# A two-layer gated cross-attention kernel: exponentials by head on ScalarE, another order of fillers, and expert picks turned ahead of the gathers

## The chip, the cores and the metric

The kernel runs on one core of a Trainium2 chip. The metric is the device time of one launch in microseconds (us), as the median of several runs. The engines are TensorE (PE, with its weight loads as PEld), VectorE (DVE), ScalarE (ACT), GpSimd (POOL) and SyncE (SP), which issues the transfers.

## The reference, cut to what matters

```python
x = x + tanh(g_xattn[0]) * L0_xattn(layernorm(x), ctx_768, Wq, Wk, Wv, Wout, bout)   # x: 8 x 512 x 512
x = x + tanh(g_ffn[0]) * L0_ffn(layernorm(x), Wc, bc, W1, b1, W2, b2)
x = x + tanh(g_xattn[1]) * L1_xattn(...)
x = x + tanh(g_ffn[1]) * L1_ffn(...)

def L0_xattn(x, context, ...):                    # context: 8 x 77 x 384, 8 heads of 64
    sim = einsum('bihd,bjhd->bhij', q, k) * 64 ** -0.5
    attn = softmax(sim, axis=-1)                  # over the 77 keys
    return einsum('bhij,bjhd->bihd', attn, v).reshape(...) @ Wout + bout

def L0_ffn(x, ...):                               # groups of 32 tokens, 128 experts
    logits = einsum('bntd,des->bntes', grouped, Wc) + bc + tie
    perm = (logits == max(logits, over the group's tokens))
    inner = relu(einsum('bnesd,esdf->bnesf', einsum(grouped, perm), W1) + b1)
    ...
```

## The kernel before, in words

Only two of the program's stages are touched.

`heads_and_choose` is the first attention and the choice of the first expert layer. The 8 batches have 4 tiles of 128 tokens each (`n` is the tile's number, 0 to 31). Every engine has its instructions written out by hand in one order; semaphores tie them. For tile `n` the chain is: `sim(n)` on PE writes the scores of 8 heads (616 columns) into two banks, `p_sim`; DVE's `center(n)` takes each head's maximum and subtracts it; ACT's `exps(n)` is one exponential over 616 columns; DVE's `normalise(n)` sums, inverts and multiplies; PE's `probabilities(n)` turns the result; ACT's `picks_copied(n)` copies it to `prob_t`; PE's `attended(n)` multiplies by the values; ACT's `out_copied(n)` and DVE's `low_out(n)` split the result into a high and a low part; PE's `projected(n)` is 12 matmuls by Wout; DVE's `residual(n)` adds. Each is written one tile ahead of its use.

Between these links stand fillers, PE work for other batches: `rows(b+1, c)` (four turns of the normalised rows, bank "X"), `query(b+1, m)` (12 matmuls, "Q"), `values(b+1)` ("V"), `choice_rows(b-1, c)` ("G") and `choice_logits(b-1)` ("L"). They share two banks, `p_a`, in the order that `number` gives; each has its copy out of the bank on ACT, and rows have a second reader, `low_rows` on DVE. Before, the fillers of a batch's first tile are four `rows` and `query 0`, of the second `query 1` and `2`, of the third `query 3` and `values`, of the fourth the choice. The start of the stage turns the context ("C"), then makes the keys ("K") and the first batch's rows and queries.

`groups_inner` gathers each group's picked tokens by matmuls with one-hot `pick` (pass `c` of 4, batch `b` of 8: PE writes 4 banks, ACT copies two of them and DVE two), then runs W1 over the gathered rows. `pick` is `pick_t` turned by PE and copied by ACT; before, this is done batch by batch inside the first pass, `picks(b+1)` ahead of the gather of batch `b`, in the banks of the gather before.

Of the kernel before, what the change touches and what calls it, by code (L numbers as in the profile page):

```python
# [21 lines left out]
ALU, ACT, AX = mybir.AluOpType, mybir.ActivationFunctionType, mybir.AxisListType  # L22
# [96 lines left out]
def heads_and_choose(nc, k, a):  # L119
# [8 lines left out]
    with ExitStack() as cx:  # L128
# [11 lines left out]
        k_t, v_n = sb("k_t", [P, DC, B * M]), sb("v_n", [M, 2, D])  # L140
        peak, total, inv = sb("peak", [P, 2, 2, H // 2]), sb("total", [P, 2, H]), sb("inv", [P, 2, H])
        prob_t = sb("prob_t", [M, H, P])
        out_h, out_l = (sb(n, [P, DC, P], F32R) for n in ("out_h", "out_l"))
# [36 lines left out]

        numbered(*(("C", i) for i in range(CTX_TILES)), *(("K", i) for i in range(2 * DC)))
        numbered(*(("X", 0, c) for c in range(DC)), *(("Q", 0, m) for m in range(DC)), ("V", 0))
        for b in range(B):
            if b + 1 < B:
                numbered(*(("X", b + 1, c) for c in range(DC)), *(("Q", b + 1, m) for m in range(DC)), ("V", b + 1))
            if b:
                numbered(*(("G", b - 1, c) for c in range(DC)), ("L", b - 1))
# [60 lines left out]
        def _(act):  # L248
# [48 lines left out]
            copy(wq_h[:], wq[:], s_wh)  # L297
            for i in range(2 * DC):
                full("K", i)
                half = B // 2 * M  # L300
                copy(k_t[:, i // 2, i % 2 * half:(i % 2 + 1) * half], bank("K", i)[:, 0:half], s_ev)
            for c in range(DC):
                rows_high(0, c)
            act.wait_ge(s_w["wout"], 16)
# [4 lines left out]
            values(0)  # L309
            exps(0)  # L310
            for b in range(B):
                behind, n = b + 1 < B, TPB * b

                if behind:
                    rows_high(b + 1, 0)
                    rows_high(b + 1, 1)
                picks_copied(n)
                if behind:
                    rows_high(b + 1, 2)
                    rows_high(b + 1, 3)  # L320
                exps(n + 1)
                out_copied(n)
                if behind:
                    query(b + 1, 0)

                picks_copied(n + 1)
                exps(n + 2)
                if behind:
                    query(b + 1, 1)
                out_copied(n + 1)  # L330
                if behind:
                    query(b + 1, 2)

                picks_copied(n + 2)
                exps(n + 3)
                if behind:
                    query(b + 1, 3)
                if b:
                    choice_rows(b - 1)
                out_copied(n + 2)  # L340
                if behind:
                    values(b + 1)
# [16 lines left out]
        def _(v):  # L359
# [23 lines left out]
            def center(n):  # L383
                v.wait_ge(s_sim, n + 1)
                nc.vector.tensor_reduce(peak[:, n % 2], scores(), AX.X, ALU.max).then_inc(s_peak, 1)
                v.wait_ge(s_peak, n + 1)
                if n >= 2:
                    v.wait_ge(s_pt, n - 1)
# [63 lines left out]
            for b in range(B):  # L452
                behind, n = b + 1 < B, TPB * b

                if b >= 2:
                    logits(b - 2)
                if behind:
                    low_rows(b + 1, 0)
                    low_rows(b + 1, 1)
                center(n + 1)  # L460
                if b:
                    residual(n - 1)
                if behind:
                    low_rows(b + 1, 2)
                    low_rows(b + 1, 3)
                normalise(n + 1)
                low_out(n)
                if b:
# [31 lines left out]
        def _(pe):  # L500
# [116 lines left out]
            pe.wait_ge(s_ev, CTX_TILES)  # L617
            for i in range(2 * DC):
                keys(i)
            for c in range(DC):  # L620
                rows(0, c)
            pe.wait_ge(s_wl, 1)
            for m in range(DC):
                query(0, m)
            pe.wait_ge(s_w["wv"], 16)
            values(0)
            sim(0)
            pe.wait_ge(s_w["wc"], 32)
            for b in range(B):
                behind, n = b + 1 < B, TPB * b  # L630

                sim(n + 1)
                if behind:
                    rows(b + 1, 0)
                    rows(b + 1, 1)
                probabilities(n)
                if behind:
                    rows(b + 1, 2)
                    rows(b + 1, 3)
                attended(n)  # L640
                if behind:
                    query(b + 1, 0)
                if b == 0:
# [5 lines left out]
                if behind:  # L649
                    query(b + 1, 1)  # L650
                attended(n + 1)
                if behind:
                    query(b + 1, 2)
                projected(n + 1)
# [3 lines left out]
                if behind:  # L658
                    query(b + 1, 3)
                attended(n + 2)  # L660
                if behind:
                    values(b + 1)
                projected(n + 2)

                if behind:
                    sim(n + 4)
                if b:
                    choice_rows(b - 1, 0)
                    choice_rows(b - 1, 1)
                probabilities(n + 3)  # L670
                if b:
# [34 lines left out]
def groups_inner(nc, k, a):  # L706
# [4 lines left out]
    with ExitStack() as cx:  # L711
# [33 lines left out]
        def _(act):  # L745
            act.wait_ge(s_b1t, 1)
            nc.scalar.activation(b1[:], p_a[:, 0, 0:QUADS], ACT.Copy).then_inc(s_b1, 1)
            def picks(b):
                act.wait_ge(s_pt, b + 1)
                nc.scalar.activation(k.pick[:, TPB * b:TPB * (b + 1), :], p_a[:, BANKS * (b % 2), :].rearrange("p (t e) -> p t e", t=TPB),  # L750
                                     ACT.Copy).then_inc(s_pick, 1)

            picks(0)
            for c in range(DC):
                if c:
                    act.wait_ge(s_w1, SETS * c)
                for b in range(B):
                    if c == 0 and b + 1 < B:
                        picks(b + 1)
                    for q in (0, 1):  # L760
# [45 lines left out]
        def _(pe):  # L806
            mm = nc.tensor.matmul
            pe.wait_ge(s_b, 16 * SETS)
# [3 lines left out]
            def picks(b):  # L812
                if b >= 2:
                    for q in range(BANKS):
                        pe.wait_ge(s_ge[q], b - 1)
                for t in range(TPB):
                    tile = TPB * b + t
                    last = nc.tensor.transpose(p_a[:, BANKS * (b % 2), t * ES:(t + 1) * ES], k.pick_t[:, tile * P:(tile + 1) * P], k.ident[:])
                last.then_inc(s_pt, 1)

            picks(0)
            for c in range(DC):
                for b in range(B):
                    if c == 0:
                        if b + 1 < B:
                            picks(b + 1)
                        pe.wait_ge(s_pick, b + 1)
# [1352 lines left out]
```

## Time and profile before

| | |
|---|---|
| median of 3 runs | 3105.18 us (3102.59 to 3112.48) |
| the profiled execution | 3105.49 us, span of its trace 3103.8 us |
| PE, PEld busy | 2769.2 us (89%), 2248.1 us (72%) |
| DVE, ACT, POOL busy | 1620.5 us (52%), 880.7 us (28%), 673.3 us (22%) |
| mean granted clock of PE | 0.942 |

Busy PE time counts matmuls that overlap in the pipeline, so the starts of PE's rows say more than their sum. The touched stages take the first 600 us of the span or so; the rest of the program is not changed.

### The profile page before, as it was taken

The numbers are of one execution on the slowest core, as the hardware profiler recorded it, in microseconds if no ns is written. First come the engines' busy times: TensorE is split into PE (matmuls) and PEld (weight loads), VectorE is DVE, ScalarE is ACT, GpSimd is POOL, SyncE is SP. The second block draws the span as 40 slices with busy tenths as digits, with TensorE's granted clock in tenths as the row PEclk, the third lists the DMA queues.
The fourth block names the chain that finished last, engine by engine and source line by source line (L and its number), as shares of the span: only waits on it lengthen the run. The fifth ranks groups of instructions, "written<-read, shape, count | busy, mean of one in ns | idle before, by whom it ended". The sixth has DMA issues, their size and how long they took to land.

```text
span 3103.8 us, 43566 instructions
## 1 busy us (share of the span) xinstructions
PE 2769.2 (89%) x17091; PEld 2248.1 (72%) x17091; DVE 1620.5 (52%) x3008; ACT 880.7 (28%) x1658; POOL 673.3 (22%) x832
## 2 busy tenths in 40 slices
PE   6999976678799865999999999999999999999990
PEld 4676754555556544898798898898888898898880
DVE  3565646654537457635545535545545445446346
ACT  2333332355522221312212212212222222222115
POOL 2111100000023113123233233233233232222112
PEclk9999987899889887999999999999999999999995
DMA  5000002531201162312313323223213223223146
GB/s 178 1 1 1 1 1 46 83 56 29 65 3 60 42 237 62 95 24 60 97 28 72 85 35 74 76 44 76 68 43 85 58 49 85 51 45 99 18 126 226
DMA packets 289957, 200.83 MB, mean 65 GB/s; under 512 B 156437, under 2 KB 223845, under 8 KB 289765
## 3 DMA queue, kind: packets, MB, share of 16 engines
q1 hardware_dynamic: 267493, 155.26, 17.5%
q0 software_dynamic: 21568, 41.97, 7.5%
q8 instruction: 132, 2.16, 0.3%
q10 hardware_dynamic: 704, 0.95, 0.1%
q14 instruction: 60, 0.49, 0.1%
HBM read 143.04 MB, written 55.05 MB: 64 GB/s over the span
## 4 chain that ended last, share of the span: by engine, by line
PE 48%; DVE 6%; ACT 3%; issue 2%; DMA 1%; SPq 0%; POOL 0%; ACTq 0%; DVEq 0%; POOLq 0%
PE e_p_h L2063 8%; PE e_p_y L2080 8%; PE e_p_h L2065 8%; PE e_p_y L2082 8%; PE e_p_h L2064 8%; PE e_p_y L2081 8%; DVE e_w_tr L1906 1%; DVE e_w_l L1912 1%; DVE e_w_l L1913 1%; ACT e_hid L1856 1%; ACT e_w_h L1834 1%; DVE e_hid_h L1935 1%; DMA e_w_raw<-in_L_ffn_fc_w 1%; ACT e_p_y L1879 1%; ACT e_p_y L1886 1%
## 5 line engine op out<-in xcount | busy, mean ns | idle before, releaser
L2063 PE MATMUL e_p_h<-e_rows_h,e_w_h 128*128 128x384 f32 (+1 forms) x1536 | 546.4, 356 | 6.8 <-DVE e_rows_l L2031 4.0
L2065 PE MATMUL e_p_h<-e_rows_h,e_w_l 128*128 128x384 f32 (+1 forms) x1536 | 547.0, 356 | 0.0
L2064 PE MATMUL e_p_h<-e_rows_l,e_w_h 128*128 128x384 f32 (+1 forms) x1536 | 544.2, 354 | 0.0
L1935 DVE CAST e_hid_h<-e_hid 128x384 fp32r<-128x384 f32 (+1 forms) x384 | 149.9, 390 | 751.4 <-PE e_p_y L2082 548.0
L2080 PE MATMUL e_p_y<-e_w_h,e_hid_h 128*128 128x512 f32 x1280 | 506.6, 396 | 0.0
L2081 PE MATMUL e_p_y<-e_w_l,e_hid_h 128*128 128x512 f32 x1280 | 505.1, 395 | 0.0
L2082 PE MATMUL e_p_y<-e_w_h,e_hid_l 128*128 128x512 f32 x1280 | 505.1, 395 | 0.0
L1771 POOL DMA_INDIRECT e_got<-normed_rows,e_index x304 | 313.1, 1030 | 82.2 <-issue 77.8
L2063 PEld LDWEIGHTS e_p_h<-e_rows_h,e_w_h 128*128 128x128 f32 x1536 | 289.1, 188 | 43.5 <-DVE e_w_l L1913 6.5
L1856 ACT ACTIVATE e_hid<-e_p_h,e_b_rest 128x384 f32<-128x384 f32 x256 | 147.4, 576 | 590.3 <-PE e_p_h L2065 489.6
L2064 PEld LDWEIGHTS e_p_h<-e_rows_l,e_w_h 128*128 128x128 f32 x1536 | 289.0, 188 | 31.3
L1766 POOL TENSOR_TENSOR e_pool_gap<-ones 128x1 f32<-128x1 f32 x184 | 48.4, 265 | 1209.0 <-DVE e_y L1953 811.0
L2065 PEld LDWEIGHTS e_p_h<-e_rows_h,e_w_l 128*128 128x128 f32 x1536 | 288.8, 188 | 20.3
L2082 PEld LDWEIGHTS e_p_y<-e_w_h,e_hid_l 128*128 128x128 f32 x1280 | 240.1, 188 | 59.9
L2081 PEld LDWEIGHTS e_p_y<-e_w_l,e_hid_h 128*128 128x128 f32 x1280 | 239.8, 187 | 47.5
L2080 PEld LDWEIGHTS e_p_y<-e_w_h,e_hid_h 128*128 128x128 f32 x1280 | 240.0, 188 | 44.8
L1937 DVE TENSOR_TENSOR e_hid_l<-e_hid,e_hid_h 128x384 fp32r<-128x384 f32 (+1 forms) x384 | 232.0, 604 | 13.3
L1834 ACT ACTIVATE e_w_h<-e_w_tr 128x512 fp32r<-128x512 f32 x128 | 81.2, 635 | 518.1 <-DVE e_w_tr L1906 518.1
L1906 DVE STREAM_TRANSPOSE e_w_tr<-e_w_raw 128x512 f32<-128x512 f32 x128 | 140.4, 1096 | 6.8 <-DMA e_w_raw<-in_L_ffn_fc_w 3.7
L1779 POOL DMA_INDIRECT sum_rows<-e_y,e_index_y x80 | 133.4, 1667 | 31.2 <-issue 31.0
L1856 ACT ACTIVATE e_hid<-e_p_h,e_b_first 128x512 f32<-128x512 f32 x128 | 86.3, 674 | 108.0 <-PE e_p_h L2065 97.6
L1834 ACT ACTIVATE e_rows_h<-e_rows_tr 128x512 fp32r<-128x512 f32 x76 | 48.0, 632 | 224.6 <-DVE e_rows_tr L1919 224.6
(309 smaller groups left out, 3776.3 us busy)
## 6 DMA issues: line engine op xcount, KB each, us to landing
e_w_raw<-in_L_ffn_fc_w SPq DMA_DIRECT2D x512, 64.0 KB, 2.1
e_w_raw<-in_L_ffn_fc_w SPq DMA_DIRECT2D x128, 256.0 KB, 2.8
x_resident<-in_x SPq DMA_DIRECT2D x8, 1024.0 KB, 13.0
f_w<-in_L_ffn_W SPq DMA_DIRECT2D x32, 256.0 KB, 3.9
s_w<-in_L_ffn_W SPq DMA_DIRECT2D x128, 64.0 KB, 2.2
x_rows<-x_resident SPq DMA_DIRECT2D x8, 1024.0 KB, 4.3
normed_rows<-r_xn SPq DMA_DIRECT2D x8, 1024.0 KB, 4.5
sum_rows<-r_xn SPq DMA_DIRECT2D x8, 1024.0 KB, 6.6
```

The source lines that it names most:

```text
L1771: g.indirect_dma_start(got[:, n % 2, q * P:(q + 1) * P], None, row_parts, bass.IndirectOffsetOnAxis(ap=index[:, q, col:col + 1], axis=0)). ...
L1834: copy = lambda out, src, s: nc.scalar.activation(out, src, ACT.Copy).then_inc(s, 1)
L1856: nc.scalar.activation(hid[:, 0:w], p_h[:, i % (LOOK + 1), 0:w], ACT.Silu, bias=(b1_rest if blk else b1_first)[:, c:c + 1]).then_inc(s_sil ...
L1906: nc.vector.transpose(w1_tr[:].rearrange("p (b q j) -> p q b j", b=DC, q=4), w1_raw[:, c % 2, :].rearrange("p (q i b) -> p q b i", q=4, b= ...
L1935: nc.vector.tensor_copy(hid_h[:, bank, 0:w], hid[:, 0:w]).then_inc(s_hh, 1)
L1937: nc.vector.tensor_tensor(hid_l[:, bank, 0:w], hid[:, 0:w], hid_h[:, bank, 0:w].bitcast(F32), ALU.subtract).then_inc(s_hl, 1)
L2063: mm(o, hi, rows_h[:, b, cols], start=b == 0, stop=False)
L2064: mm(o, hi, rows_l[:, b, cols], start=False, stop=False)
L2065: last = mm(o, lo, rows_h[:, b, cols], start=False, stop=b == DC - 1)
L2080: mm(o, hid_h[:, i % 2, cols], w2_h[:, c, :], start=c == 0, stop=False)
L2081: mm(o, hid_h[:, i % 2, cols], w2_l[:, c, :], start=False, stop=False)
L2082: last = mm(o, hid_l[:, i % 2, cols], w2_h[:, c, :], start=False, stop=c == HC - 1)
```

## The change

The normal form of the softmax is kept. `center` now takes the maximum and multiplies the 128x8 peaks by -1; `exps` is eight exponentials of 77 columns, read from `p_sim`, with the negated peak as bias and a running sum (`accum_out`) that gives `total`; `normalise` loses its sum. `sim(n+1)` therefore waits for the exponentials of tile `n`, where it waited for the subtraction. The fillers get another order, on PE, ACT and DVE alike: `values` and the four `rows` in a batch's first tile, two queries each in the second and third. At the start, keys and rows alternate and ACT's wait for Wq stands behind the first two keys. In `groups_inner` all 32 tiles of `pick_t` are turned at the block's start, into all eight banks, and copied from there.

```diff
-        numbered(*(("X", 0, c) for c in range(DC)), *(("Q", 0, m) for m in range(DC)), ("V", 0))
+        for c in range(DC):
+            numbered(("K", DC + c), ("X", 0, c))
+        numbered(("V", 0), *(("Q", 0, m) for m in range(DC)))
...
             def exps(n):
                 act.wait_ge(s_sub, n + 1)
-                pr = prob[:, n % 2].rearrange("p a h m -> p (a h m)")
-                nc.scalar.activation(pr, pr, ACT.Exp).then_inc(s_exp, 1)
+                if n >= 2:
+                    act.wait_ge(s_pt, n - 1)
+                for h in range(H):
+                    last = nc.scalar.activation(prob[:, n % 2, h // 4, h % 4, :], p_sim[:, h // 4, h % 4 * M:(h % 4 + 1) * M], ACT.Exp,
+                                                scale=1.0, bias=minus_peak[:, n % 2, h:h + 1], accum_out=total[:, n % 2, h:h + 1])
+                last.then_inc(s_exp, 1)
...
-            act.wait_ge(s_w["wq"], 16)
             for i in range(CTX_TILES):
                 full("C", i)
...
+            keys(0)
+            keys(1)
+            act.wait_ge(s_w["wq"], 16)
+            copy(wq_h[:], wq[:], s_wh)
...
-                nc.vector.tensor_tensor(prob[:, n % 2], scores(), peak[:, n % 2].unsqueeze(3).broadcast_to([P, 2, H // 2, M]),
-                                        ALU.subtract).then_inc(s_sub, 1)
+                nc.vector.tensor_scalar(minus_peak[:, n % 2, :], peak[:, n % 2].rearrange("p a h -> p (a h)"), -1.0, None,
+                                        ALU.mult).then_inc(s_sub, 1)
...
-                nc.vector.tensor_reduce(total[:, n % 2, :], pr, AX.X, ALU.add).then_inc(s_sum, 1)
-                v.wait_ge(s_sum, n + 1)
...
             def sim(n):
                 b, t = n // TPB, n % TPB
                 if n:
-                    pe.wait_ge(s_sub, n)
+                    pe.wait_ge(s_exp, n)
...
-                if behind:
-                    sim(n + 4)
                 if b:
                     choice_rows(b - 1, 0)
                     choice_rows(b - 1, 1)
+                if behind:
+                    sim(n + 4)
                 probabilities(n + 3)
...
+            for b in range(B):
+                for t in range(TPB):
+                    tile = TPB * b + t
+                    last = nc.tensor.transpose(p_a[:, b, t * ES:(t + 1) * ES], k.pick_t[:, tile * P:(tile + 1) * P], k.ident[:])
+                last.then_inc(s_pt, 1)
             pe.wait_ge(s_b, 16 * SETS)
+            pe.wait_ge(s_pick, 1)
...
                     pe.wait_ge(s_xn, B * c + b + 1)
+                    if c == 0 and b < 2:
+                        pe.wait_ge(s_pick, BANKS * (b + 1))
```

On ACT, from the third tile of batch 1 to the first of batch 2, before. `h_v_n` is the copy of V, `h_g_xn_t` that of the turned choice rows, `h_prob_t` is `picks_copied`, `h_prob` is `exps`, `h_out_h` is `out_copied`, `h_xn_h` the rows' high part, `L271` `choice_rows`.

```order
L249 ACTIVATE h_q_t<-h_p_a 128x512
L271 ACTIVATE h_xn<-x_resident,h_g_shift,pick_rstd 128x512 x4
L249 ACTIVATE h_out_h<-h_p_out 128x512
L249 ACTIVATE h_v_n<-h_p_a 77x512
L249 ACTIVATE h_g_xn_t<-h_p_a 128x512 x2
L249 ACTIVATE h_prob_t<-h_p_pt 77x1024
L249 ACTIVATE h_g_xn_t<-h_p_a 128x512 x2
L282 ACTIVATE h_prob<-h_prob 128x616
L249 ACTIVATE h_out_h<-h_p_out 128x512
L249 ACTIVATE h_xn_h<-h_p_a 128x512 x2
L249 ACTIVATE h_prob_t<-h_p_pt 77x1024
```

The same place in the change.

```order
L252 ACTIVATE h_out_h<-h_p_out 128x512
L274 ACTIVATE h_xn<-x_resident,h_g_shift,pick_rstd 128x512 x4
L252 ACTIVATE h_q_t<-h_p_a 128x512
L252 ACTIVATE h_g_xn_t<-h_p_a 128x512 x2
L252 ACTIVATE h_prob_t<-h_p_pt 77x1024
L252 ACTIVATE h_g_xn_t<-h_p_a 128x512 x2
L287 ACTIVATE h_prob,h_total<-h_p_sim,h_minus_peak 128x77 x8
L252 ACTIVATE h_out_h<-h_p_out 128x512
L252 ACTIVATE h_v_n<-h_p_a 77x512
L287 ACTIVATE h_prob,h_total<-h_p_sim,h_minus_peak 128x77 x8
L252 ACTIVATE h_prob_t<-h_p_pt 77x1024
L252 ACTIVATE h_xn_h<-h_p_a 128x512 x2
```

In the third tile `out_copied` has moved ahead of the choice rows. In the first tile of a batch the copy of V and the next tile's eight exponentials have moved ahead of `picks_copied`, and the copies of the rows behind it. In the last tile the exponentials stand ahead of `out_copied`, as before.

On PE, the first pass of `groups_inner`: `L809` turns the bias, `L818` the picks, `L837` gathers, `L848` is W1. Before:

```order
L809 MATMUL f_p_a<-ident,f_b_n 128x32
L818 MATMUL f_p_a<-ident,pick_t 128x128 x8
L837 MATMUL f_p_a<-pick,f_xn 128x128 x16
L818 MATMUL f_p_a<-ident,pick_t 128x128 x4
L837 MATMUL f_p_a<-pick,f_xn 128x128 x16
```

And in the change:

```order
L819 MATMUL f_p_a<-ident,pick_t 128x128 x32
L823 MATMUL f_p_a<-ident,f_b_n 128x32
L838 MATMUL f_p_a<-pick,f_xn 128x128 x128
L849 MATMUL f_p_a<-f_rows,f_w 32x128 x128
```

The turns that stood between the gathers of the first pass now stand in one run ahead of the bias.

## Rows read from the trace of the kernel before

**Rows 1.** PE rows from the fifth to the last batch: start, duration (us), wait

```profile
307.63 1.12 PE L580 MATMUL h_p_sim<-h_k_t,h_q_t 64*128 64x77 f32 x16
...
358.09 1.12 PE L580 MATMUL h_p_sim<-h_k_t,h_q_t 64*128 64x77 f32 x16
...
365.29 0.47 PE L548 MATMUL h_p_a<-h_xn_h,h_wq_h 128*128 128x512 f32 x1 [1.74 <-DVE h_xn_l L381]
...
392.43 0.50 PE L608 MATMUL h_p_y<-h_wout_h,h_out_h 128*128 128x512 f32 x1 [0.95 <-DVE h_out_l L410]
...
395.43 1.12 PE L580 MATMUL h_p_sim<-h_k_t,h_q_t 64*128 64x77 f32 x16
...
398.29 1.04 PE L533 MATMUL h_p_a<-ident,h_xn 128*128 128x128 f32 x8
...
399.56 1.09 PE L600 MATMUL h_p_out<-h_prob_t,h_v_n 77*64 77x128 f32 x16 [0.24 <-ACT h_prob_t L249]
...
403.73 0.79 PE L608 MATMUL h_p_y<-h_wout_h,h_out_h 128*128 128x512 f32 x1
...
407.01 1.12 PE L580 MATMUL h_p_sim<-h_k_t,h_q_t 64*128 64x77 f32 x16
```

**Rows 2.** Two batches: busy time by engine, then PEclk, the granted clock

```profile
306.00:357.00 51.00, 47.86 (x306) 35.64 (x305) 30.92 (x59) 18.48 (x29) 8.39 (x12) 0.97 0.00 1
357.00:407.00 50.00, 46.88 (x307) 34.60 (x306) 26.04 (x45) 18.48 (x29) 6.29 (x9) 1.00 0.00 1
```

**Rows 3.** The start of the stage, in order of time

```profile
13.36 1.54 PE L520 MATMUL h_p_a<-ident,h_ctx 128*128 128x128 f32 x6 [13.36 <-DMA h_ctx<-in_ctx]
...
20.89 0.87 ACT L249 ACTIVATE h_ctx_t<-h_p_a 128x384 f32<-128x384 f32 x2 [16.02 <-DMA h_wq<-in_L_xattn_Wq]
...
24.27 15.07 PE L527 MATMUL h_p_a<-h_ctx_t,h_wk 128*128 128x308 f32 x48 [0.57 <-ACT h_ctx_t L249]
...
55.42 2.74 PE L556 MATMUL h_p_a<-h_wv,h_ctx_t 128*77 128x512 f32 x6
...
58.08 1.12 PE L580 MATMUL h_p_sim<-h_k_t,h_q_t 64*128 64x77 f32 x16
```

**Rows 4.** A group of ACT's rows: 77 columns with a bias; busy us, mean ns, idle before

```profile
L1116 ACT ACTIVATE c_qk<-c_p_a,c_bias 128x77 f32<-128x77 f32 x32 | 7.8, 325 | 28.7 <-PE c_p_a L1268 28.7
```

**Rows 5.** ACT's rows with a running sum, in order of time

```profile
3051.99 0.67 ACT L1886 ACTIVATE e_p_y<-e_sum_h,e_minus_mean 128x512 f32<-128x512 f32 x1
3052.61 0.19 ACT L1886 ACTIVATION_READ_ACCUMULATOR e_p_y<-e_sum_h,e_minus_mean 128x1 f32 x1
3052.70 0.67 ACT L1886 ACTIVATE e_p_y<-e_sum_l,e_minus_mean 128x512 f32<-128x512 f32 x1
```

**Rows 6.** ACT and DVE in the last tile of batch 6

```profile
398.49 1.02 ACT L249 ACTIVATE h_prob_t<-h_p_pt 77x1024 f32<-77x1024 f32 x1 [0.23 <-PE h_p_pt L589]
...
400.36 0.72 ACT L282 ACTIVATE h_prob<-h_prob 128x616 f32<-128x616 f32 x1
...
400.97 0.59 ACT L249 ACTIVATE h_out_h<-h_p_out 128x512 fp32r<-128x512 f32 x1
...
402.89 0.68 DVE L410 TENSOR_TENSOR h_out_l<-h_p_out,h_out_h 128x512 fp32r<-128x512 f32 x1
```

**Rows 7.** `groups_inner`, first pass and second, in order of time

```profile
479.00 0.31 PE L809 MATMUL f_p_a<-ident,f_b_n 32*128 32x32 f32 x1 [7.62 <-DMA f_b_n<-in_L_ffn_b]
...
479.60 1.97 PE L818 MATMUL f_p_a<-ident,pick_t 128*128 128x128 f32 x8 [0.29 <-ACT f_b L747]
...
484.87 1.28 DVE L791 COPY f_rows<-f_p_a 128x512 f32<-128x512 f32 x2
...
512.57 3.70 PE L848 MATMUL f_p_a<-f_rows,f_w 128*32 128x128 f32 x128 [1.95 <-DVE f_rows L791]
...
524.92 1.29 DVE L791 COPY f_rows<-f_p_a 128x512 f32<-128x512 f32 x2 [0.55 <-PE f_p_a L837]
...
539.23 3.70 PE L848 MATMUL f_p_a<-f_rows,f_w 128*32 128x128 f32 x128 [1.62 <-DVE f_rows L791]
```

More of the change, by code:

```diff
@@ L179, in numbered @@
                 number[turn] = len(number)
-        numbered(*(("C", i) for i in range(CTX_TILES)), *(("K", i) for i in range(2 * DC)))
-        numbered(*(("X", 0, c) for c in range(DC)), *(("Q", 0, m) for m in range(DC)), ("V", 0))
+        numbered(*(("C", i) for i in range(CTX_TILES)), *(("K", i) for i in range(DC)))
+        for c in range(DC):
+            numbered(("K", DC + c), ("X", 0, c))
+        numbered(("V", 0), *(("Q", 0, m) for m in range(DC)))
         for b in range(B):
             if b + 1 < B:
-                numbered(*(("X", b + 1, c) for c in range(DC)), *(("Q", b + 1, m) for m in range(DC)), ("V", b + 1))
+                numbered(("V", b + 1), *(("X", b + 1, c) for c in range(DC)), *(("Q", b + 1, m) for m in range(DC)))
             if b:
@@ L296, in _, with keys @@
                 copy(ctx_t[:, :, P * i:P * i + w], bank("C", i)[:, 0:CC * P].rearrange("p (c m) -> p c m", c=CC)[:, :, 0:w], s_ev)
-            copy(wq_h[:], wq[:], s_wh)
-            for i in range(2 * DC):
+            def keys(i):
                 full("K", i)
@@ L301, in _ @@
                 copy(k_t[:, i // 2, i % 2 * half:(i % 2 + 1) * half], bank("K", i)[:, 0:half], s_ev)
+            keys(0)
+            keys(1)
+            act.wait_ge(s_w["wq"], 16)
+            copy(wq_h[:], wq[:], s_wh)
+            keys(2)
+            keys(3)
             for c in range(DC):
+                keys(DC + c)
                 rows_high(0, c)
+            values(0)
             act.wait_ge(s_w["wout"], 16)
@@ L314, in _ @@
                 if behind:
+                    values(b + 1)
+                exps(n + 1)
+                picks_copied(n)
+                if behind:
                     rows_high(b + 1, 0)
                     rows_high(b + 1, 1)
-                picks_copied(n)
+                out_copied(n)
                 if behind:
@@ L320, in _ @@
                     rows_high(b + 1, 3)
-                exps(n + 1)
-                out_copied(n)
-                if behind:
-                    query(b + 1, 0)
                 picks_copied(n + 1)
@@ L328, in _ @@
                 if behind:
-                    query(b + 1, 1)
+                    query(b + 1, 0)
                 out_copied(n + 1)
                 if behind:
-                    query(b + 1, 2)
+                    query(b + 1, 1)
                 picks_copied(n + 2)
@@ L336, in _ @@
                 if behind:
-                    query(b + 1, 3)
+                    query(b + 1, 2)
+                out_copied(n + 2)
                 if b:
                     choice_rows(b - 1)
-                out_copied(n + 2)
                 if behind:
-                    values(b + 1)
+                    query(b + 1, 3)
                 if b:
@@ L456, in _ @@
                     logits(b - 2)
+                center(n + 1)
+                if b:
+                    residual(n - 1)
+                normalise(n + 1)
                 if behind:
@@ L459, in _ @@
                     low_rows(b + 1, 1)
-                center(n + 1)
-                if b:
-                    residual(n - 1)
+                low_out(n)
                 if behind:
@@ L617, in _ @@
             pe.wait_ge(s_ev, CTX_TILES)
-            for i in range(2 * DC):
+            for i in range(DC):
                 keys(i)
             for c in range(DC):
+                keys(DC + c)
                 rows(0, c)
+            pe.wait_ge(s_w["wv"], 16)
+            values(0)
             pe.wait_ge(s_wl, 1)
@@ L633, in _ @@
                 if behind:
+                    values(b + 1)
+                probabilities(n)
+                if behind:
                     rows(b + 1, 0)
                     rows(b + 1, 1)
-                probabilities(n)
+                attended(n)
                 if behind:
@@ L639, in _ @@
                     rows(b + 1, 3)
-                attended(n)
-                if behind:
-                    query(b + 1, 0)
                 if b == 0:
@@ L649, in _ @@
                 if behind:
-                    query(b + 1, 1)
+                    query(b + 1, 0)
                 attended(n + 1)
                 if behind:
-                    query(b + 1, 2)
+                    query(b + 1, 1)
                 projected(n + 1)
@@ L658, in _ @@
                 if behind:
-                    query(b + 1, 3)
+                    query(b + 1, 2)
                 attended(n + 2)
                 if behind:
-                    values(b + 1)
+                    query(b + 1, 3)
                 projected(n + 2)
-                if behind:
-                    sim(n + 4)
                 if b:
@@ L745, in _ @@
         def _(act):
-            act.wait_ge(s_b1t, 1)
-            nc.scalar.activation(b1[:], p_a[:, 0, 0:QUADS], ACT.Copy).then_inc(s_b1, 1)
-            def picks(b):
+            for b in range(B):
                 act.wait_ge(s_pt, b + 1)
-                nc.scalar.activation(k.pick[:, TPB * b:TPB * (b + 1), :], p_a[:, BANKS * (b % 2), :].rearrange("p (t e) -> p t e", t=TPB),
+                nc.scalar.activation(k.pick[:, TPB * b:TPB * (b + 1), :], p_a[:, b, :].rearrange("p (t e) -> p t e", t=TPB),
                                      ACT.Copy).then_inc(s_pick, 1)
-            picks(0)
+                if b == 1:
+                    act.wait_ge(s_b1t, 1)
+                    nc.scalar.activation(b1[:], p_a[:, 0, 0:QUADS], ACT.Copy).then_inc(s_b1, 1)
             for c in range(DC):
@@ L807, in _ @@
             mm = nc.tensor.matmul
+            for b in range(B):
+                for t in range(TPB):
+                    tile = TPB * b + t
+                    last = nc.tensor.transpose(p_a[:, b, t * ES:(t + 1) * ES], k.pick_t[:, tile * P:(tile + 1) * P], k.ident[:])
+                last.then_inc(s_pt, 1)
             pe.wait_ge(s_b, 16 * SETS)
+            pe.wait_ge(s_pick, 1)
             nc.tensor.transpose(p_a[:, 0, 0:QUADS], b1_n[:], k.ident[0:QUADS, 0:QUADS]).then_inc(s_b1t, 1)
             pe.wait_ge(s_b1, 1)
[L812 to L821, printed above, removed]
             for c in range(DC):
                 for b in range(B):
[L824 to L827, printed above, removed]
                     pe.wait_ge(s_xn, B * c + b + 1)
+                    if c == 0 and b < 2:
+                        pe.wait_ge(s_pick, BANKS * (b + 1))
                     if b >= 2:
```

11 lines of the change are left out of this document (2 added, 9 removed).

## The prediction

> **What bounds the kernel now.** I read the busy shares first (PE 89%), then PE's rows in order of time over the touched stages, then the rows of ACT and DVE around each of PE's waits. In the attention loop PE is the bound, with small waits, and these are all that the change can win or lose there, since PE's matmuls stay the same. [rows 1] show one batch, 358.09 to 407.01, or 48.92 us, for batch 6; batches 1 to 5 have the same waits. There are three places. In the first tile, `query 0` starts at 365.29, 7.20 us after `sim`, and waited 1.74 for the rows' low part. The work between is `sim`, two pairs of turned rows, the probabilities and `attended`. By the starts in the last tile (395.43, 398.29, 399.56) `sim`, one pair of turns and the probabilities take 2.86; a second pair takes about 0.95 and `attended` about 1.05, so 4.85 in all, and PE lost 2.35. In the third tile `projected` waited 0.95 (1.1 with the refill of the pipeline), because ACT's four choice rows stand ahead of `out_copied`. In the last tile `attended` waited 0.24 (0.3). Together about 3.8 us a batch.
>
> The clock takes more. The batch before took 358.09 - 307.63 = 50.46 us [rows 1], and the windows give PE 0.97 of the granted clock there and 1.00 in batch 6 [rows 2]: 1.0 is the 2.4 GHz level and the missing part was spent at 1.2 GHz. So one such low stretch costs 50.46 - 48.92 = 1.5 us. It followed the 1.74 us wait in some batches, and not in others, at the same wait. I put the count before at about eight in the loop, the last batch with its longer waits included.
>
> In front of the loop the start is bound by a wait that has nothing to do with PE: ACT idled 16.02 us for Wq's transfer before it copied the first context turns, which PE had done from 13.36 [rows 3]. In `groups_inner` the first pass, from the bias at 479.00 to W1 at 512.57, is a chain of gather, copies, turns, gather; the second pass, without turns between, needs 524.92 to 539.23 from the first DVE copy to W1 [rows 7].
>
> **The change, part by part. The eight exponentials.** The nearest row for one is ACT's group with a bias column and a running sum: 0.67 us for 512 columns, followed by a read of the accumulator of 0.19, and the next ACTIVATE starts 0.71 after the last [rows 5]. So the read adds 0.04 to the duration: the rest of it overlaps. A 77-column ACTIVATE with a bias takes 0.325 [rows 4], hence about 0.36 a head and 2.9 us for eight, against 0.72 for the single one [rows 6]. Bounds: if the read is not overlapped at all, 0.325 + 0.19 = 0.51 and 4.1 us. From below, 0.67 less 435 columns at 0.84 ns (1.02 us for 1024 columns against 0.59 for 512 [rows 6]) is 0.30, so 0.34 a head and 2.7 us. I take 2.9.
>
> The Trainium skill, "ScalarE: Activation LUTs", What ACT_TABLE_LOAD costs, gives an ACTIVATE with a pointer bias 280 ns + 0.833 ns a column, with 93 ns of overlap back to back; that is 251 ns a head, 2.1 us for eight, as an estimate from that page. For 512 columns it would give a pace of 0.61, where the rows have 0.71 with the read of the sum, so the measured pace decides. By the page's figure the whole sum below would come out some 14 us lower.
>
> **First tile of a batch.** ACT's new order is copy of V, exponentials of `n+1`, `prob_t` copy of `n`, two high rows, `out_copied`. Count from the start of `sim(n+1)`. PE does `sim`, V (2.66: 55.42 to 58.08 [rows 3]), the probabilities and two turns, 2.86 + 2.66 = 5.5, and then needs `prob_t`. ACT gets V at 1.1 + 2.74 = 3.8, copies it in about 0.6 (4.4), runs the exponentials to 7.3 and copies `prob_t` in 1.02: 8.2, with 0.1 of overlap. PE waits 2.7. `attended` ends at 9.3; `out_copied` (0.6) and `low_out` (0.7) follow it to 10.65, while the second pair of turns waits in small bits for `low_rows`. `projected` starts at 10.7, for 7.5 of work: 3.2 lost against 2.35, so +0.85. `query 0` now comes a tile later and waits for nothing.
>
> **Last tile.** The exponentials start 0.8 after `attended` (400.36 against 399.56 [rows 6, 1]) and end at 3.7. From there to `low_out` it took 402.89 - 401.08 = 1.8 [rows 6]; a DVE pass over 616 columns is 0.8 of it, and the removed sum takes one such pass away: 1.0. `low_out` 0.7 ends at 5.4, where PE, after the choice logits, was ready at 403.73 - 399.56 = 4.17 [rows 1]. So +1.3, a wait that was not there. **Third tile.** `out_copied` is ahead of the choice rows: -1.1. In the second and third tiles two queries cover the chain with about 0.9 us to spare; if the exponentials were longer than 3.75 that cover would be gone. Per batch +0.85 + 1.3 - 1.1 = +1.0, over batches 1 to 6 +6. Batch 0 has no choice work: +2.1. In the last batch nothing fills: the first tile's `prob_t` copy waits for the exponentials (+2.2), the next two tiles' `out_copied` does (+1.3 each), and the third gets its 1.1 back: +3.7.
>
> **Start.** ACT's first copy of the context can start at about 14.2 (three of six turns of the row at 13.36) instead of 20.89: -6.7. Keys and rows alternate, so the waits for the row copies vanish: from the end of the keys (39.3) to `sim(0)` (58.08) lie 18.7 us [rows 3] with 15.8 of work (four queries of 2.8, as `projected`'s 12 matmuls, V 2.66, turns 1.9), about -2.7; the last query's copy, that V covered, stands alone now, +0.7. `sim(1)` waits for the exponentials of tile 0 instead of the subtraction: +2.9 + 0.2 (negation) - 0.8 = +2.3. Together -6.4. The Wq copy and its low part lie beside the keys.
>
> **Clock.** The longest wait grows from 1.74 to 2.7 us and is followed by short work with more waits. I take three more low stretches than before, one in each batch that had none and one in batch 0: +4.6. Bounds: none left in the loop (-12), or one more in each of seven batches (+10.5).
>
> **`groups_inner`.** From the first DVE copy (484.87) to W1 (512.57) the first pass took 27.7, the second 14.3 [rows 7]: at most -13.4. Against it: the 32 turns now stand ahead of the bias turn. Eight took 1.97 [rows 7], so 32 take about 7.9 at that pace, half at the other level; the 7.62 us wait for the bias transfer covers most, less the barrier between the blocks. I take 1.8 late, and 1.0 more since the second batch's gather must wait until all eight pick copies have left the banks. So -10.6, between -8 and -13.4.
>
> **Sum:** -6.4 + 2.1 + 6.0 + 3.7 + 4.6 - 10.6 = -0.6. The profiled execution took 3105.49 us, 0.3 above the median of the three runs; the forecast is 3105. DVE's 1.4 us less a tile is worth nothing by itself: it is idle where it counts.
>
> **The rivals.** About 0.3% (9 us) is what a measurement of this kernel can tell from no change. (a) Slower by the clock: one more low stretch in every batch. For it: low stretches come after waits, and there are now two a batch. Against it: the 1.74 us wait was not always followed by one. 4.6 becomes about 15: 3115. It decides from six more stretches. (b) Slower by the exponentials: the reads do not overlap on short tiles, 4.1 us. A tile's exponentials lie on PE's path 18 times (`sim(1)`, seven first and seven last tiles, three in the last batch), so 18 x 1.2 = 22, and the cover of the middle tiles runs out, 14 x 0.35 = 5: 3131. It decides from 0.42 a head. Against it: 0.09 of 0.19 overlaps at each side in [rows 5]. (c) Faster by a shorter pace: reads hidden wholly and 0.25 a head, 18 x 0.8 = 14 less: 3091. Against it: no row of ACT has that pace. It is the pace that the page named above would give. (d) Faster by the clock: V and the turns keep PE dense enough that no low stretch is left in the loop: -12 - 4.6: 3088. Against it: the longer wait.
>
> **How the numbers follow.** My forecast, within 0.3%: 0.58. (a) 0.14, (b) 0.06, (c) 0.10, (d) 0.12. So faster 0.22, same 0.58, slower 0.20. The range takes in (a), (c) and the bounds of the gather, and leaves out (b) and (d), 0.18 together: 3090 to 3118.
>
> **What would show it.** Right: ACT's copies of the context begin near 14 us; `sim(1)` starts near 55; rows of 77-column ACTIVATEs 0.36 apart; a wait of PE for `prob_t` of 2.7 us in each batch's first tile and of about 1 us for `out_l` in its last, none in its third; a batch of 50 us at the full level; W1 within 18 us of the first DVE copy. Wrong: a pace off 0.36, batches of 52 us with more low clock, or W1's transfers late after the shorter first pass.

## The result, and the profile after

| kernel | median us | range, runs | against before, 95% interval |
|---|---|---|---|
| before | 3107.19 | 3102.59 to 3115.18, 6 | |
| after | 3092.39 | 3084.16 to 3098.29, 6 | 0.9949 [0.9928, 0.9969] |

The change made the kernel faster by 0.5%, some 15 us. The forecast of no change (3105) did not come true; the time lies in the forecast's range, near its lower end. The profiled execution took 3090.45 us (span 3088.7), 15.0 less than the profiled one of before. All sums below compare these two executions.

Batch 6 on PE, after: start, duration, operation, and in brackets PE's wait and what ended it. It answers to [rows 1].

```profile
355.46 1.12 PE L590 MATMUL h_p_sim<-h_k_t,h_q_t 64*128 64x77 f32 x16
...
363.33 1.09 PE L610 MATMUL h_p_out<-h_prob_t,h_v_n 77*64 77x128 f32 x16 [2.27 <-ACT h_prob_t L252]
364.64 1.22 PE L543 MATMUL h_p_a<-ident,h_xn 128*128 128x128 f32 x8 [0.21 <-DVE h_xn_l L395]
365.85 0.50 PE L618 MATMUL h_p_y<-h_wout_h,h_out_h 128*128 128x512 f32 x1
...
368.84 1.12 PE L590 MATMUL h_p_sim<-h_k_t,h_q_t 64*128 64x77 f32 x16
...
393.13 1.12 PE L590 MATMUL h_p_sim<-h_k_t,h_q_t 64*128 64x77 f32 x16
...
396.39 1.09 PE L610 MATMUL h_p_out<-h_prob_t,h_v_n 77*64 77x128 f32 x16 [0.24 <-ACT h_prob_t L252]
...
401.46 0.51 PE L618 MATMUL h_p_y<-h_wout_h,h_out_h 128*128 128x512 f32 x1 [0.34 <-DVE h_out_l L420]
```

The waits stand where the prediction put them (`prob_t` in the first tile, `out_l` in the last, none in the third), but they are shorter. The next batch starts at 404.46, so this one took 49.00 us against 48.92 in [rows 1]: the new order neither won nor lost in a batch at the full clock level.

Two batches by windows, after (busy time of PE, PEld, DVE, ACT, POOL with instructions, then the granted clock), beside [rows 2]:

```profile
305.00:355.00 50.00, 46.94 (x303) 35.38 (x302) 25.50 (x53) 25.46 (x89) 7.72 (x12) 0.97 0.01 1
355.00:404.00 49.00, 45.94 (x304) 34.10 (x303) 20.81 (x40) 25.46 (x89) 6.04 (x9) 1.00 0.00 1
```

The low stretches are still there: batches 1 to 6 took 50.30, 49.00, 50.20, 48.99, 50.21 and 49.00, three with one, where before four had one (50.36, 50.44, 50.43, 48.91, 50.46, 48.92).

ACT's exponentials, as a group of rows over the stage (busy us, mean ns, idle before) and then two neighbours in order of time, beside [rows 4, 5]:

```profile
L287 ACT ACTIVATE h_prob<-h_p_sim,h_minus_peak 128x77 f32<-128x77 f32 x256 | 78.1, 328 | 8.8 <-DVE h_minus_peak L401 8.8
L287 ACT ACTIVATION_READ_ACCUMULATOR h_prob<-h_p_sim,h_minus_peak 128x1 f32 x256 | 53.8, 210 | 0.0
```

```profile
359.85 0.31 ACT L287 ACTIVATE h_prob<-h_p_sim,h_minus_peak 128x77 f32<-128x77 f32 x1
360.05 0.20 ACT L287 ACTIVATION_READ_ACCUMULATOR h_prob<-h_p_sim,h_minus_peak 128x1 f32 x1
360.14 0.32 ACT L287 ACTIVATE h_prob<-h_p_sim,h_minus_peak 128x77 f32<-128x77 f32 x1
```

One head follows the other after 0.30 us, so eight take 2.4 us and not 2.9. The read begins 0.1 before its ACTIVATE ends, and the next ACTIVATE 0.1 after the read began. The copy that PE waits for in this tile starts right behind the eight, 2.4 after the first of them:

```profile
362.25 1.04 ACT L252 ACTIVATE h_prob_t<-h_p_pt 77x1024 f32<-77x1024 f32 x1
```

The start on PE, after, beside [rows 3]:

```profile
13.48 3.74 PE L530 MATMUL h_p_a<-ident,h_ctx 128*128 128x128 f32 x15 [13.48 <-DMA h_ctx<-in_ctx]
17.79 9.59 PE L537 MATMUL h_p_a<-h_ctx_t,h_wk 128*128 128x308 f32 x30 [0.57 <-ACT h_ctx_t L252]
...
49.67 1.12 PE L590 MATMUL h_p_sim<-h_k_t,h_q_t 64*128 64x77 f32 x16 [0.69 <-ACT h_q_t L252]
54.66 2.00 PE L590 MATMUL h_p_sim<-h_k_t,h_q_t 64*128 64x77 f32 x16 [3.86 <-ACT h_prob L287]
```

The keys start 6.5 earlier than 24.27 and `sim(0)` 8.4 earlier than 58.08; the wait for the first exponentials is at its predicted place.

`groups_inner`, beside [rows 7]. The last row of PE in the stage ahead of it is that of the last choice logits, before:

```profile
466.02 5.36 PE L568 MATMUL h_p_a<-h_g_xn_t,h_wc 128*128 128x512 f32 x8 [0.78 <-ACT h_g_xn_t L249]
```

And after, from those logits to W1:

```profile
467.77 5.54 PE L578 MATMUL h_p_a<-h_g_xn_t,h_wc 128*128 128x512 f32 x8 [0.78 <-ACT h_g_xn_t L252]
...
476.59 3.69 PE L819 MATMUL f_p_a<-ident,pick_t 128*128 128x128 f32 x32 [3.28 <-PEq L2112]
480.31 0.25 PE L823 MATMUL f_p_a<-ident,f_b_n 32*128 32x32 f32 x1
481.91 1.17 PE L838 MATMUL f_p_a<-pick,f_xn 32*128 32x128 f32 x32 [1.35 <-ACT pick L759]
...
486.11 1.28 DVE L799 COPY f_rows<-f_p_a 128x512 f32<-128x512 f32 x2
...
500.41 3.70 PE L849 MATMUL f_p_a<-f_rows,f_w 128*32 128x128 f32 x128 [1.62 <-DVE f_rows L799]
```

W1 starts 12.2 earlier than 512.57, though the last choice logits before it start 1.75 later (467.77 against 466.02): 13.9 gained. The 32 turns took 3.69 us, not 7.9; the bias turn behind them waits for nothing. The first DVE copy of gathered rows stands at 486.11, so W1 comes 14.3 behind it, as in the second pass of [rows 7].

### The profile page after: what moved, and what is told of

Read it like the earlier page. It is cut to its first block, busy times and chain, and to the rows that moved or that the text cites. A ratio compares the mean times of both kernels' runs of the same rounds, so it can differ in the third digit from the quotient of the medians.

```text
span 3088.7 us, 43996 instructions
## 1 busy us (share of the span) xinstructions
PE 2767.1 (90%) x17091; PEld 2250.1 (73%) x17091; DVE 1577.9 (51%) x2976; ACT 936.2 (30%) x2138; POOL 669.1 (22%) x832
## 4 chain that ended last, share of the span: by engine, by line
PE 48%; DVE 6%; ACT 3%; issue 2%; DMA 1%; SPq 0%; POOL 0%; ACTq 0%; DVEq 0%; POOLq 0%
PE e_p_h L2064 8%; PE e_p_y L2081 8%; PE e_p_h L2066 8%; PE e_p_y L2083 8%; PE e_p_y L2082 8%; PE e_p_h L2065 8%; DVE e_w_tr L1907 1%; DVE e_w_l L1913 1%; DVE e_w_l L1914 1%; ACT e_hid L1857 1%; ACT e_w_h L1835 1%; DVE e_hid_h L1936 1%; ACT e_p_y L1887 1%; ACT e_p_y L1880 1%; DVE e_rows_tr L1920 1%
## 5 line engine op out<-in xcount | busy, mean ns | idle before, releaser
L1767 POOL TENSOR_TENSOR e_pool_gap<-ones 128x1 f32<-128x1 f32 x184 | 48.3, 264 | 1206.9 <-DVE e_y L1954 811.1
```

## The experiments

All are timed against the kernel before on the same chip. "Batches" are the starts of `sim(4b+1)` from one to the next in the profiled run, for the six middle ones. A gain or loss in us is worked out from the ratio, on 3105.5 us, and so can differ from the difference of two medians.

| run | against before [95%] | batches 1 to 6, us |
|---|---|---|
| after | 0.9949 [0.9928, 0.9969] | 49.0, three with 50.2 to 50.3 |
| e1_groups | 0.9959 [0.9940, 0.9977] | 48.9, three with 50.4 |
| e2_start | 0.9977 [0.9962, 0.9993] | 48.9, three with 50.4 |
| e3_softmax | 1.0029 [1.0013, 1.0045] | 49.4 to 49.5, all |
| e4_old_softmax | 0.9896 [0.9873, 0.9918] | 46.8, 47.0 the first |
| e9_attention | 1.0036 [1.0021, 1.0051] | 49.0, three with 50.1 to 50.2 |
| e10_first_tile | 0.9889 [0.9866, 0.9912] | 47.2 to 47.3, all |
| e5_exps_behind | 0.9861 [0.9843, 0.9879] | 46.7, all |
| e6_old_behind | 0.9865 [0.9845, 0.9886] | 46.3, all |
| e7_sum_on_dve | 0.9954 [0.9936, 0.9971] | 48.6, two with 50.0 to 50.1 |
| e8_long_wait | 0.9928 [0.9909, 0.9946] | 48.3 to 48.4, four with 49.2 to 49.7 |

### The parts of the change, one by one

**e1_groups**: before, with

```diff
 def _(pe):
+    for b in range(B):
+        for t in range(TPB): ...transpose(p_a[:, b, ...], k.pick_t...)
+        last.then_inc(s_pt, 1)
     pe.wait_ge(s_b, 16 * SETS)
```

> The kernel before with the new groups_inner alone: the attention stage is untouched, the 32 turns of the picks stand in one row ahead of the bias turn. The prediction on record gives -10.6 us (3095 against 3105.5), because eight turns took 1.97 us and so the 32 would take 7.9. The trace of the changed kernel shows the 32 turns in 3.69 us, so the theory read from it gives -14 (3091.5): W1 would start 14.3 us after the first DVE copy, as in the second pass. Rival: the W1 set that now starts earlier waits for weights or the gain is given back in the passes behind, 0 us.

The medians are 3092.37 and 3106.59; by the ratio it is 12.7 us less (0.41% of 3105.5), with 7 to 19 in the interval. The 10.6 on record and the 14 read from the trace both lie in that and are not told apart. The rival's 0 does not: the gain of the first pass is kept to the end.

**e2_start**: before, with

```diff
-            act.wait_ge(s_w["wq"], 16)
             for i in range(CTX_TILES):
...
             for c in range(DC):
+                keys(DC + c)
                 rows(0, c)
...
+            values(0)
```

> The kernel before with the new start alone (context copies no longer behind the wait for Wq, second keys and rows in turn, V ahead of the queries); the loop and the softmax are the old ones. The prediction on record has -8.7 for this part (its -6.4 without the 2.3 of the first exponentials): about 3096.8, sim(0) 8 to 9 us earlier than 58.08. Rival: the time comes back in the first batch, which waits for something else that has its own date (the second batch's rows, Wout, the statistics): under -4 us at the end of the loop.

`sim(0)` stands at 49.68 and `sim(1)` at 52.70, 8.4 ahead of before, and the last `sim` of the loop at 420.19, 8.6 ahead of 428.81: in these two executions nothing was given back. Of the total 7.1 us show (2 to 12), which holds the 8.7 and does not by itself exclude the rival's 4.

**e9_attention**: before, with the softmax by head and the new order in the loop, both as in the diff of the change:

```diff
                 sim(n + 1)
                 if behind:
+                    values(b + 1)
+                probabilities(n)
+                if behind:
```

> The kernel before with the softmax by head and the new order of fillers alone; its start and groups_inner are the old ones. The prediction on record gives for this part 2.1 + 6.0 + 3.7 + 4.6 + 2.3 (first exponentials) = 18.7 us more, 3124. Read from the trace of the changed kernel: a middle batch at the full level costs 0.1 more instead of 1.0, the low stretches cost nothing more in all, so about 4 to 8 more, 3108 to 3113, which is also what is left of the changed kernel's time when e1_groups and e2_start are taken off it. Rival: the parts do not add, and this alone is faster than before (the changed order gets its gain only from the clock): below 3100.

3115.79, or 11.2 us more (7 to 16). The rival falls; the number on record lies above the interval, and the 4 to 8 read from the trace at its lower edge. The terms measured in the table further down, with 2.0 for the first exponentials, give 2.0 + 5.7 + 0.5 - 2.3 + 4.3 = 10.2, a sum that the expectation left out. The three parts make -12.7 - 7.1 + 11.2 = -8.6, each within about 5, against the measured -15.8: they agree within their errors and no better.

### What the softmax by head costs, and where

**e3_softmax**: the softmax alone, in the old order.

```diff
-                nc.scalar.activation(pr, pr, ACT.Exp).then_inc(s_exp, 1)
+                for h in range(H):
+                    last = nc.scalar.activation(prob[:, n % 2, h // 4, h % 4, :], ...
+                last.then_inc(s_exp, 1)
```

> The kernel before with the softmax by head alone, in the old order of fillers and with the old start and groups. At the pace of 0.30 us a head that the trace of the changed kernel shows, the eight take 2.4 us where one took 0.72. In the old order they stand behind four high rows and ahead of out_copied, so projected of the first tile should start about 1.2 us later in seven batches, the last tile lose about 0.5 in six, the last batch 3 to 4 and sim(1) 1.6: +12 to +18 us, 3117 to 3123. Theory that the shorter work of DVE pays for it: 0 or less. Theory on record (0.36 a head): +18 to +25.

9.0 us more (4 to 14): below the 12 to 18 expected, which only the upper end of the interval reaches, and above the 0 of the rival. `projected` of the first tile did not start later: that tile takes 12.35 us for 12.97, because PE's wait for the rows' low part, which DVE makes, fell from 1.74 to 1.11. So the shorter work of DVE pays for a part. PE's wait moved to `out_l`, 1.49 for 0.95 in the third tile and 0.34 for none in the last. A batch at the full level is 0.5 longer, but none had a low stretch.

**e4_old_softmax**: the changed kernel with the old softmax.

```diff
-                for h in range(H):
-                    last = nc.scalar.activation(prob[:, n % 2, h // 4, h % 4, :], ...
+                nc.scalar.activation(pr, pr, ACT.Exp).then_inc(s_exp, 1)
```

> The changed kernel with the old softmax (subtraction on DVE, one exponential over 616 columns, sum on DVE; sim waits for the subtraction): order of fillers, start and groups are the new ones. If the 2.27 us wait for prob_t in the first tile, the 0.34 in the last and the 3.86 at sim(1) come from the eight exponentials, they shrink to about 0.6, 0 and 2.3, and the last batch gets some 3 us back: 15 us less than the changed kernel, about 3076, -0.9% against before. Rival: the first tile's wait is set by the copy of V and the order, and the softmax by head costs nothing net since it takes 1.4 us a tile off DVE: the changed kernel's time, 3091.

3072.65, -1.04%. The first tile on PE:

```profile
289.92 1.12 PE L589 MATMUL h_p_sim<-h_k_t,h_q_t 64*128 64x77 f32 x16
295.97 1.09 PE L609 MATMUL h_p_out<-h_prob_t,h_v_n 77*64 77x128 f32 x16 [0.45 <-ACT h_prob_t L251]
297.65 1.22 PE L542 MATMUL h_p_a<-ident,h_xn 128*128 128x128 f32 x8 [0.59 <-DVE h_xn_l L390]
301.75 1.12 PE L589 MATMUL h_p_sim<-h_k_t,h_q_t 64*128 64x77 f32 x16
```

The wait for `prob_t` is 0.45 where it was 2.27, and the tile takes 11.83 us instead of 13.38. So the softmax by head takes 16.5 us away again (0.9949 - 0.9896; by the two intervals, give or take 9; 15 had been expected). If the parts add, the order of fillers is good for 12.5 us without the new softmax (-32.3 + 12.7 + 7.1); that order was not run by itself.

**e10_first_tile**: the changed kernel, exponentials moved in the first tile alone (DVE's `normalise` behind `low_out` likewise).

```diff
-                exps(n + 1)
                 picks_copied(n)
...
                 out_copied(n)
+                exps(n + 1)
```

> The changed kernel with the exponentials moved behind out_copied (and normalise behind low_out) in the first tile of each batch alone; the other tiles stay. Theory that the wait for prob_t in the first tile carries most of what the softmax by head costs: batches at the full level take about 47 us instead of 49.0, none shows a low stretch, and the first tile of the last batch gets 3 back: 16 to 22 us less than the changed kernel, 3071 to 3076. Rival, that the last tiles and the last batch carry it (as e5_exps_behind moved all of them at once): under 8 us less.

-1.11%, 18.6 us less than the changed kernel. The first tile on PE, after that move:

```profile
344.41 1.09 PE L610 MATMUL h_p_out<-h_prob_t,h_v_n 77*64 77x128 f32 x16 [0.24 <-ACT h_prob_t L252]
345.71 1.22 PE L543 MATMUL h_p_a<-ident,h_xn 128*128 128x128 f32 x8 [0.20 <-DVE h_xn_l L395]
```

2.03 us of wait are gone, in every batch, and a batch takes 47.24 for 49.00: some 0.3 came back in the second tile (12.00 for 11.72). The rival falls.

**e5_exps_behind**: the same, and in the last tile and the last batch too.

```diff
-                if behind:
-                    exps(n + 4)
                 out_copied(n + 3)
+                if behind:
+                    exps(n + 4)
```

> The changed kernel, by-head softmax kept, with the eight exponentials of the next tile moved behind the copies that PE waits for: in the first tile behind prob_t, two high rows and out_copied, in the last tile and the whole last batch behind out_copied, and DVE's normalise behind low_out there. Theory: the softmax by head costs only by where its 2.4 us stand in ACT's queue; the 2.27 us wait for prob_t, the 0.3 for out_l and about 5 us of the last batch's waits go, batches at the full level take 46.2 to 46.5 instead of 49.0: 20 to 27 us less than the changed kernel, 3065 to 3072. Rival: ACT has too little room, the wait only moves to sim (which waits for the exponentials) or to the next tile: under 8 us less.

3059.83, -1.39%: 43 us less than before and 27 less than the changed kernel, where 20 to 27 stood. The wait for `prob_t` in the stage is 7.8 us in 18 (24.5 after), that for `out_l` 5.7 in 4 (12.5 in 10). The rival falls: ACT has the room.

**e6_old_behind**: this order with the old softmax (edits of e4_old_softmax and e5_exps_behind together).

```diff
-                exps(n + 1)
                 picks_copied(n)
...
+                exps(n + 1)
```

> The same order as e5_exps_behind with the old softmax (as in e4_old_softmax). Theory: with the exponentials off PE's path it no longer matters which softmax it is, so this is within 5 us of e5_exps_behind, about 3066, and 4 to 8 less than e4_old_softmax (its waits of 0.45 and 0.59 in the first tile and some in the last batch). Rival: the by-head softmax is dearer or cheaper by itself (ACT 2.4 against 0.7, DVE 1.4 less a tile): over 8 us between the two.

0.9865 against 0.9861: no difference that can be measured, and 9.6 us less than e4_old_softmax, give or take 9. Once the eight exponentials stand behind the copies that PE waits for, it hardly matters which softmax it is (a batch takes 46.3 with the old one and 46.7 by head); the 16.5 us are a matter of the place in ACT's queue. DVE's `normalise`, which waits for the exponentials, moved with them in these runs, so its own place was not tried apart. e5_exps_behind and e6_old_behind are the fastest versions, 0.9% below the changed kernel.

**e7_sum_on_dve**: the changed kernel without the running sums.

```diff
-    ... bias=minus_peak[:, n % 2, h:h + 1], accum_out=total[:, n % 2, h:h + 1])
+    ... bias=minus_peak[:, n % 2, h:h + 1])
...
+                nc.vector.tensor_reduce(total[:, n % 2, :], pr, AX.X, ALU.add).then_inc(s_sum, 1)
```

> The changed kernel with the running sums left out of the exponentials and the sum over 616 columns back on DVE, so no read of the accumulator follows an exponential. Theory A: the read takes ACT's next start by about 0.1 us, so the pace falls from 0.30 to 0.20 a head, eight in 1.6 us. Theory B: the pace of 0.30 is the ACTIVATE's own (0.33 long) and the read is hidden: 0.30 still. The Trainium skill's page ScalarE: Activation LUTs, section What ACT_TABLE_LOAD costs, would give an estimate of 0.25. By A the wait for prob_t falls by 0.8 in seven first tiles and sim(1) by 0.6, against 0.2 more in the last tiles, so 4 to 7 us less than the changed kernel (3085 to 3088); by B the added DVE pass costs 0.8 on last tiles: 5 us more.

ACT in a first tile, in order of time:

```profile
357.84 1.79 ACT L287 ACTIVATE h_prob<-h_p_sim,h_minus_peak 128x77 f32<-128x77 f32 x8
359.49 1.05 ACT L252 ACTIVATE h_prob_t<-h_p_pt 77x1024 f32<-77x1024 f32 x1
```

Eight take 1.65 to the next start, 0.21 a head: theory A. The read costs 0.1 a head. The Trainium skill, "ScalarE: Activation LUTs", What ACT_TABLE_LOAD costs, gives 280 ns + 0.833 ns a column for such an ACTIVATE; for 77 columns that is an estimate of 344 ns, and the rows have 333 here and 328 in the changed kernel. With the overlap of 93 ns that the same section gives, the pace is an estimate of 251 ns; the rows here are 206 apart, an overlap of some 0.13 us, and 300 apart with the read. Of the 4 to 7 us less than the changed kernel that I put on it nothing showed in the total: 0.9954 is 1.6 us more than 0.9949, not told apart. PE's wait for `prob_t` fell to 1.54 and a batch at the full level to 48.63, 0.4 less; but the sum on DVE holds up the rows' low part and `out_l` (0.59 and 0.43 where it was 0.21 and 0.34). In the profiled executions W1 came 2.3 earlier (498.15 for 500.41), and the stages behind it, which are the same, took 5.8 more.

### The clock

**e8_long_wait**: e4_old_softmax with three copies to a spare tile ahead of the `prob_t` copy in the first tile.

```diff
+                    for i in range(3):
...
+                        nc.scalar.activation(spare[:], p_pt[:, 0:H // 2, :], ACT.Copy).then_inc(s_spare, 1)
                 picks_copied(n)
```

> e4_old_softmax (whose first tile waits 0.45 for prob_t, and whose six middle batches all take 46.8 us, none with a low stretch) with three copies of half of p_pt to a spare tile ahead of the prob_t copy of each first tile, about 1.7 us, so that its wait is about as long as in the changed kernel, about 2.2. Theory that a wait of this length in a tile of short matmuls brings the low stretches: about every second middle batch takes 1.2 to 1.5 us more than the others, as before and after; in all +12 for the waits and +4 for the clock, 3088 to 3090. Rival, that something else brings them: all six batches take 48.5, no difference between them, 3084 to 3086.

`attended` in the first tiles of batches 5 and 6, the same wait in both:

```profile
306.11 1.68 PE L617 MATMUL h_p_out<-h_prob_t,h_v_n 77*64 77x128 f32 x16 [2.19 <-ACT h_prob_t L253]
...
355.33 1.09 PE L617 MATMUL h_p_out<-h_prob_t,h_v_n 77*64 77x128 f32 x16 [2.19 <-ACT h_prob_t L253]
```

In the first the matmuls behind the wait are slow and its batch took 49.23, in the second not, and it took 48.27; four of six batches had it, none in e4_old_softmax. The longer wait alone brought the low stretches back. In total the run lost 9.9 us against e4_old_softmax, less than the 12 to 16 expected, though the six batches grew by 13.5 (280.97 to 294.43). In the profiled executions the rest came back where the two kernels are the same: `sim(1)` stood 1.9 earlier (50.69 for 52.62) and the stages from W1 on took 1.7 less.

## Where the prediction missed and where it held

The sum on record came to -0.6, the profiled executions differ by -15.0. Term by term, with the trace of after:

| term | predicted | measured |
|---|---|---|
| start, to `sim(1)` | -6.4 | -6.4 (61.10 to 54.66) |
| batch 0 | +2.1 | +5.7 (46.39 to 52.10) |
| six batches, full level | +6.0 | +0.5 (48.91 to 49.00 each) |
| clock, same six | +4.6, with batch 0 | -2.3 |
| last batch | +3.7 | +4.3 |
| `groups_inner` | -10.6 | -13.9 |
| stages behind, unchanged | 0 | -2.9 |

A term of one pair of executions carries the scatter of both. From W1 to the end, where all kernels are the same, the twelve profiled executions took 2582.5 to 2593.4 us.

- **The eight exponentials** were mis-sized: 0.36 a head was predicted, 0.34 was the lower bound, 0.30 it is. The nearest row with a running sum has 512 columns, and there the read added 0.04 [rows 5]; on 77 columns the next ACTIVATE starts 0.02 before the last one ends, read and all. The step that failed is the 77-column duration of 0.325 taken whole as the pace, with the read's 0.04 on top: without the read the exponentials are 0.21 apart, so they overlap by some 0.13, which the sum put at nothing, and the read costs 0.1 (e7_sum_on_dve). Rival (c) had named a shorter pace, but as 0.25.
- **First and last tile** were mis-sized for that reason: the wait for `prob_t` is 2.27 and not 2.7, the tile costs 0.57 and not 0.85 (13.38 against 12.97, with 0.16 less work in it); the last tile costs 0.7 and not 1.3 (11.33 against 11.58, with a pair of turns, 0.95, less). The third tile gave 1.2 for 1.1 predicted.
- **The clock** was wrong for the six batches: three more low stretches were predicted for them and batch 0 together, and the six had one fewer. The step that failed is "The longest wait grows from 1.74 to 2.7 us ... I take three more low stretches than before". The one fewer is no effect of the change that could be shown: e1_groups and e2_start run the loop of before and had three of six too. e8_long_wait shows that a longer wait in the first tile brings low stretches, in four of six batches. Nor is its length all: e3_softmax has 1.49 us for `out_l` in the third tile of each batch, between rows of long matmuls, and no low stretch, e7_sum_on_dve 1.54 us among the short turns, and two. What decides in which batches the clock falls stays open.
- **Batch 0** was low by 3.6; some 2 of these are the clock of before's one profiled execution, which took 46.4 there at a granted clock of 0.96, where e1_groups and e2_start, with the same instructions, took 48.5 and 48.4 at 0.89 and 0.90. In after it was 0.86.
- **`groups_inner`** was mis-sized: the 1.8 us for late turns and the 1.0 for the banks were not needed. W1 comes 14.3 after the first DVE copy, the whole 13.4 that the prediction had as its bound, and that copy is 0.5 earlier against the last choice logits (18.34 for 18.84) and not late. The turns ran at 0.115 us each, half of the 0.25 in [rows 7], and the bias turn behind them did not wait. The size depends on the clock that this execution had: from the last choice logits to W1 the eight profiled executions with the new block took 30.8 to 34.7, the four with the old one 45.7 to 49.8.
- **The start** came to the -6.4 that were worked out, in part by luck: `sim(0)` gained 8.4 and not 8.7, the first exponentials cost 2.0 and not 2.3, and `sim(0)` stands at 47.7 to 50.2 in the eight executions with the new start, at 58.1 to 61.7 in the four with the old. e2_start shows the gain kept to the end of the loop.
- The last 2.9 us arise in stages that no edit touches, within the scatter given above.

In the main loop the waits stood where they were predicted: the by-head softmax is late for `prob_t` and eats what the order gives. The experiments price this at 16.5 us given up, and the prediction saw only that the two nearly cancel. Their sizes, the clock and `groups_inner` were missed, most of them to the same side, and that the time lies in the range is in part luck: it is 2.4 above the lower end, and single runs of the changed kernel went from 3084 to 3098.

## What to carry to other kernels

Split a change into its parts before judging it by its sum: here one part (the softmax by head, as it was queued) gave up about as much as the whole change gained (16.5 against 15.8). On an engine that feeds PE, work for the next tile goes behind the copies that PE waits for now; with that order, eight short instructions cost no more here than one long, as far as the total can tell. A price taken from a row of another shape should get a wider bound than that row's own spread.

## What the runs showed of the hardware

A 77-column exponential with a bias column follows the last after 0.21 us alone (e7_sum_on_dve) and 0.30 with a running sum (after), though it lasts 0.33; with 512 columns and a running sum the pace is 0.71 [rows 5]. The same 32 turns of 128 columns took 3.69 us in four runs (after, e1, e5, e6) and 6.40 to 6.48 in four others (e4, e7, e8, e10), at the same place in the program, behind the same wait of 3.28 to 3.29 us. The granted clock was 1.00 in the turns of after and 0.56 in those of e10. In after, e1 and e6 the eight choice logits ahead of the wait were the slow ones instead (5.30 to 5.54 us, against 3.67 in e4, e7, e8 and e10); in e5 neither was. In e10, to be set beside the rows of after further up:

```profile
444.42 3.67 PE L578 MATMUL h_p_a<-h_g_xn_t,h_wc 128*128 128x512 f32 x8 [0.78 <-ACT h_g_xn_t L252]
451.37 6.41 PE L819 MATMUL f_p_a<-ident,pick_t 128*128 128x128 f32 x32 [3.28 <-PEq L2112]
```
